# Sums of squares moved behind the turns of the next batch, and its first projection in front of the third and fourth output tile

## The edit

On TensorE the sums of squares move behind all four turns of the next batch. There TensorE also waits for all of the turned rows, high and low parts, and does the next batch's first projection (f of unit 0) before output tiles 2 and 3, instead of after them. VectorE takes the low parts of all four chunks ahead of the mean square and the first two additions. ScalarE takes its first measuring pass of the boundary after the fourth chunk instead of after the second.

```diff
+            def forget(u):
+                wait(pe, keep_done, u)
+                wait(pe, gate_done, u)
+                project(ps_f, 0, u % C).then_inc(f_done, 1)
+
             def units(b):
...
-                    wait(pe, keep_done, u)
-                    wait(pe, gate_done, u)
-                    project(ps_f, 0, e).then_inc(f_done, 1)
+                    if first(b) or e > 0:
+                        forget(u)
...
                 out_chunks(b - 1, 1, range(C - 1))
-                square_sums(b - 1)
                 out_chunks(b - 1, 0, (C - 1,))
                 turn_x(b, 2)
                 out_chunks(b - 1, 1, (C - 1,))
                 turn_x(b, 3)
+                square_sums(b - 1)
+                pe.wait_ge(xT_hi, C * (b + 1))
+                pe.wait_ge(xT_lo, C * (b + 1))
+                forget(C * b)
                 out_project(b - 1, 2)
                 out_project(b - 1, 3)
...
                     act.activation(xT[:, 0, c, :], turned(b, c)[:, :], ACT.Copy).then_inc(xT_hi, 1)
-                    if c == 1 and b == 1:
+                    if c == C - 1 and b == 1:
                         measure_ctx(1)
-                    elif c == 1:
+                    elif c == C - 1:
                         measure(7 * (b - 1), 7 * (b - 1) + 5)
...
                 low_x(b, 0)
                 low_x(b, 1)
+                low_x(b, 2)
+                low_x(b, 3)
                 mean_square(b - 1)
                 residual(b - 1, 0)
-                low_x(b, 2)
                 residual(b - 1, 1)
-                low_x(b, 3)
                 stats_of_x1(b - 1, 0)
```

## The computation

```python
x = x + hgrn(layernorm(x))                   # the change lies here
x = x + class_experts(layernorm(x))
x = x + top2_of_8_experts(layernorm(x))

def hgrn(x):
    i, f, g = x @ Wi.T, x @ Wf.T, x @ Wg.T
    gate = sigmoid(f)
    o = scan(gate, silu(i) * (1 - gate))     # o[t] = gate[t] * o[t-1] + input[t]
    rms = rsqrt(mean(g * g) + EPS)
    return (g * rms * gnorm * o * sigmoid(o)) @ Wo.T
```

## Where the time went without the edit

| | |
|---|---|
| median of 3 runs | 688.59 us (685.23 to 689.3) |
| the profiled execution's own time | 687.39 us |
| its span | 685.6 us |
| TensorE busy | 594.9 us (87%) |
| VectorE busy | 441.9 us (64%) |
| ScalarE busy | 299.4 us (44%) |
| GpSimd busy | 221.0 us (32%) |

### One profiled run, no edit

The page is one execution under the profiler, slowest core; times in us unless marked ns, Lnnn a source line. Parts: engine busy times, 40 slices in busy tenths (PEclk is TensorE's granted clock), DMA queues, the critical chain, the costliest instruction groups (busy, mean ns, idle before and its releaser), DMA issues.

```text
span 685.6 us, 9931 instructions
## 1 busy us (share of the span) xinstructions
PE 594.9 (87%) x3084; PEld 383.4 (56%) x3084; DVE 441.9 (64%) x761; ACT 299.4 (44%) x424; POOL 221.0 (32%) x219
## 2 busy tenths in 40 slices
PE   2986998999899799999997703899999999999981
PEld 2864877787777556555654502455555555555540
DVE  6798488778789567776674497355555555555550
ACT  4635566656654267766765300233232233232320
POOL 2011111101203235555643314034444434443331
PEclk9999899899999999999999955999999999999996
DMA  8863544834303846777781531054444555444532
GB/s 300 320 241 123 198 176 175 312 148 163 119 31 113 311 168 236 280 264 280 268 292 65 193 143 44 19 92 90 81 84 86 93 94 88 82 82 89 93 62 31
DMA packets 46576, 105.03 MB, mean 153 GB/s; under 512 B 4864, under 2 KB 4864, under 8 KB 46272
## 3 DMA queue, kind: packets, MB, share of 16 engines
q0 software_dynamic: 14512, 40.38, 24.1%
q1 hardware_dynamic: 24624, 49.34, 20.2%
q10 hardware_dynamic: 7392, 14.68, 5.9%
HBM read 74.76 MB, written 29.62 MB: 152 GB/s over the span
## 4 chain that ended last, share of the span: by engine, by line
PE 61%; DVE 21%; ACT 6%; DMA 5%; issue 4%; POOL 1%; SPq 0%; DVEq 0%; ACTq 0%; POOLq 0%
PE bank L579 17%; PE bank L580 16%; PE bank L581 16%; PE bank L718 7%; DVE scan_state L1093 3%; DMA x_rows_dram<-x_norm,row_of_slot 2%; PE bank L737 2%; DVE scan_state L1096 2%; DVE scan_input L1087 2%; DVE scan_state L1100 2%; DVE scan_input L1084 2%; DVE mixed_T L1103 2%; ACT sigmoid_o L925 1%; DMA out_rows<-y_rows,row_of_slot 1%; DMA attn_raw<-in_wfT 1%
## 5 line engine op out<-in xcount | busy, mean ns | idle before, releaser
L557 POOL DMA_INDIRECT out_rows<-y_rows,row_of_slot x39 | 61.8, 1586 | 139.9 <-DVE y_rows L1649 115.2
L579 PE MATMUL bank<-x_norm_T,attn_w 128*128 128x512 f32 x192 | 76.7, 399 | 8.4 <-ACT g_squared L933 4.4
L580 PE MATMUL bank<-x_norm_T,attn_w 128*128 128x512 f32 x192 | 75.5, 393 | 0.0
L581 PE MATMUL bank<-x_norm_T,attn_w 128*128 128x512 f32 x192 | 75.3, 392 | 0.0
L1031 ACT ACTIVATE hidden<-hidden_pre 128x512 f32<-128x512 f32 x39 | 24.5, 629 | 112.0 <-DVE hidden_pre L1640 112.0
L579 PE MATMUL bank<-expert_w,x_T 128*128 x156 | 59.8, 383 | 2.2 <-DVE x_T L1634 2.1
L579 PE MATMUL bank<-expert_w,hidden_T 128*128 x156 | 59.1, 379 | 1.8 <-DVE hidden_T L1653 1.8
L580 PE MATMUL bank<-expert_w,x_T 128*128 x156 | 59.6, 382 | 0.0
L581 PE MATMUL bank<-expert_w,x_T 128*128 x156 | 59.6, 382 | 0.0
L580 PE MATMUL bank<-expert_w,hidden_T 128*128 x156 | 59.1, 379 | 0.0
L581 PE MATMUL bank<-expert_w,hidden_T 128*128 x156 | 59.1, 379 | 0.0
(11 more groups left out here) (267 smaller groups left out, 1380.7 us busy)
## 6 DMA issues: line engine op xcount, KB each, us to landing
to_measure<-in_expert_w ACTq DMA_DIRECT2D x14, 1024.0 KB, 5.4
raw<-in_expert_w SPq DMA_DIRECT2D x10, 1024.0 KB, 5.6
ctx_stage<-in_expert_w SPq DMA_DIRECT2D x6, 1024.0 KB, 5.4
attn_raw<-in_ctxT SPq DMA_DIRECT2D x4, 1024.0 KB, 13.2
x_residual<-in_x SPq DMA_DIRECT2D x16, 256.0 KB, 4.3
x_rows_dram<-x_residual SPq DMA_DIRECT2D x16, 256.0 KB, 4.4
fc_bias_rows<-in_fc_b SPq DMA_DIRECT2D x2, 2048.0 KB, 10.8
x_norm<-in_x SPq DMA_DIRECT2D x3, 1024.0 KB, 5.8
```

The costliest lines, as they stand in the source:

```text
L557: pool.indirect_dma_start(out=out, out_offset=bass.IndirectOffsetOnAxis(ap=row3[:, j:j + 1], axis=0), in_=yb[:, j % 2, :], in_offset=None, ...
L579: pe.matmul(dst, lhs_lo, rhs[0], start=(n == 0), stop=False)
L580: pe.matmul(dst, lhs_hi, rhs[0], start=False, stop=False)
L581: return pe.matmul(dst, lhs_hi, rhs[1], start=False, stop=last)
```

## Forecast, written ahead of the run

TensorE's gapless chain at a boundary was taken as the bound, its work only reordered. 2 x (0.5 + 1.4) = 3.8 us, less 1 for the clock, was written 688.6 + 2.9 = 691.5 us; 8 in 10 between 687 and 696.

## On the chip

The kernel now needs 0.71% more time.

With the change the kernel takes 693.09 us (median of 22 runs, 688.07 to 696.61), before 687.41 us (median of 22, 684.6 to 692.09). The ratio is 1.0071, with a 95% interval of 1.0048 to 1.0093: slower by 0.7%, 4.9 us of 687.4. Every ratio here compares means of the runs in the faster of two states that executions of one kernel fall into, so it need not be the ratio of the medians, which lie 5.7 us apart.

What follows compares the result with a forecast made beforehand.

Steps and rivals of the forecast that it cites:

- VectorE's tail: Ahead of third and fourth batch: addition, statistics, four splits end 2.7 us nearer the first unit, slack 1.33: 1.4 us lost each.
- No loss ahead of the second batch: Boundary ahead of the second batch: VectorE's slack is 3.90 us and there are no splits, so nothing is lost.
- TensorE's idle time: TensorE at boundaries ahead of the third and fourth batch: 0.5 us of added idle at each.
- a later start: TensorE starts with output chunk 3, needing VectorE's low part at 121.42; sums could start at 120.92: 0.5 us idle.
- the wait for the turned rows: After the last turn: about 1.4 us on ScalarE and VectorE, covered by the sums (1.53 us) or leaving 0.3 us.
- The low clock: TensorE at the boundary: lower clock maybe a little shorter, fewer small products following the idle stretch; 1 us taken off.
- the next unit starts sooner only if an idle stretch of TensorE goes: TensorE's boundary chain, 120.92 to past 138.02 us: work only reordered, no idle stretch within, so no earlier unit.
- The sum: Boundaries ahead of third and fourth batch: 2 x (0.5 + 1.4) = 3.8 us slower at most, before 1 us off.
- The strongest rival: Moved projection's 12 matmuls take about twice 0.23 us at three boundaries: some 7 us more, 698.5 us; over 1% slower: 0.13.

## Afterwards

### Why the time rose by less than one per cent, and which steps of the prediction held

The kernel became slower by 4.9 us (ratio 1.0071, 1.0048 to 1.0093). That is inside the range that was given, and more than the 2.9 us that was forecast, which lies just under the interval (3.3 to 6.4 us). The main cause: the moved projection puts the fourth output tile 2.7 us closer to the next batch's first unit, VectorE's work behind that tile (addition, statistics, four splits) no longer ends in time, and the first unit starts 1.31 us late at two boundaries. Beside it stand new idle stretches of TensorE, 3.3 us at like clocks; in the traces a shorter low clock gave 3.0 us of that back.

- **VectorE's tail: held.** The prediction took 2.7 us less time against a slack of 1.33 us, so 1.4 us lost at each of two boundaries. The trace shows 1.31 us at each: VectorE's product with i started 1.94 us after the start of ScalarE's sigmoid of i, where it was 0.63. Two runs carry it. With the splits moved ahead of the third tile's addition, and TensorE's new order kept, the ratio to the kernel before was 1.0014 (0.998 to 1.0049). With TensorE's old order, and the four splits done twice, it was 1.0053 (1.002 to 1.0086). So the tail by itself is worth 3.7 us (1.4 to 5.9), and without it 1.0 us (-1.4 to 3.4) is left of the loss. These are results of 12 executions each; in the one trace of either run the clock and the later stages, which differ by several us, outweigh the tail's 2.7 us. The Trainium skill, PSUM — Partial Sum Buffer, section "Engine vs sequencer instructions", has VectorE's queue as strict FIFO; by that the unit can't pass the splits, and the trace agrees: the product began at 138.78 us, as they ended, though its input from ScalarE was ready at 137.44 (136.84 + 0.60).
- **No loss ahead of the second batch: held for VectorE.** It still stood idle for 1.18 us in front of the first unit there, 2.7 us less than the 3.90 before. TensorE's bare wait, below, fell there too.
- **TensorE's idle time: mis-sized.** The prediction took 0.5 us at two boundaries for a later start. For the wait for the turned rows it allowed at most 0.3 us, which it left out of its sum, as it costed the sums of squares that cover it at the low clock, 1.53 us; ahead of the fourth batch the trace of the kernel before has them at 1.05. They ran at the full clock, 0.79 us of the chain, so 0.67 us of the wait lay bare, at all three boundaries. The later start was 0.64 us at two. At like clocks (0.92 or 0.91) the sigmoid of i came 0.64, 1.28 and 1.36 us later than with TensorE's old order: 20.16, 20.01 and 20.07 us after the last product with g, against 19.52 and 18.73 in the run with the splits done twice and 18.71 before. That is 3.3 us, where 1.0 was taken. At the full clock it is less: ahead of the fourth batch 0.78 us, 18.52 us with the splits moved ahead against 17.74 with them done twice, as the old order itself then waited 0.41 us for an addition.
- **The low clock: mis-sized, the other way.** 1 us was taken off for a shorter low clock. In both traces of the changed kernel the granted clock at the first two boundaries was 0.92, in both of the kernel before 0.84, which is worth 1.44 and 1.58 us: 3.0 us. The reason that was given, fewer small products behind the idle stretch, is not borne out: TensorE's old order had 0.92 there too in the run with the splits done twice, at the first boundary before that run did anything else than the kernel before. So the gain does not belong to the change alone; why the stretches differ is left open. The prediction also held that the next unit starts sooner only if an idle stretch of TensorE goes. That missed the clock: the first boundary became 0.8 us shorter, though no idle stretch went.
- **The sum.** At the boundaries: 2 x 1.31 = 2.6 us by VectorE, 3.3 by TensorE, 3.0 back by the clock, 2.9 us net, as the traces show (61.87 us before, 64.75 after; 61.87 and 64.69 in second traces). The two errors nearly cancel, so that these 2.9 us equal the forecast is luck. (By its own terms, 3.8 - 1, the forecast should have read 2.8.) At clocks near 0.92 the loss is 5.9 us, more than the 3.8 us that the prediction gave as the most; the 4.9 us of the many runs lie between 2.9 and 5.9. The 2.0 us between the traces' 2.9 and the runs' 4.9 are not assigned: the later stages, the same in both programs, took 460.4 and 464.0 us in two executions after, and 460.2 and 461.1 before.
- **The strongest rival, that late sums hold the clock down through the moved projection: fell.** That projection ran at 0.23 us a matmul. (The rival was priced at 7 us; 12 matmuls of 0.23 us more at three boundaries are 8.3.)

What the two parts of the change do for each other was not in the prediction. With the projection alone moved the kernel took 697.1 us (688.8 before, ratio 1.0112): TensorE stood idle for 1.5 to 2.2 us in front of it, until the turned rows were there. With the sums alone moved it took 704.0 us (ratio 1.0222): the third output tile waits 2.7 us for the mean square and the first addition, and the clock falls behind that wait at two boundaries. Together they cover most of each other's waits, and what remains is slower than the order before, which had no such wait.

### What to carry to other kernels

At a given clock, reordering an engine that has no idle stretch inside the chain can't make its last result come sooner. Ask what each result in the middle now comes later for, and compare that with the idle time printed in front of its consumer: 2.7 us later against 1.33 us of slack was the loss here, to a tenth. Work that is not urgent (the splits) goes ahead of an engine's wait, not behind the last thing that the next stage needs. Cost a filler at both clocks when it is to cover a wait: the sums of squares took 1.53 us of the chain at a granted clock of 0.63 and 0.79 us at the full one, and the wait was 1.46 us (0.79 + 0.67).

### What the runs showed of the hardware that was not expected

TensorE's old order ran through the same boundary, the first one, at a granted clock of 0.84 in two executions and of 0.92 in a third, in which nothing was changed up to there. The changed order ran through the second and the third at 0.92 in two executions, and at 1.00 in the one with the splits moved ahead. Each such step was worth 1.4 to 1.6 us of about 20. Whole executions of one kernel spread over 7.5 us (684.6 to 692.09 before, 22 runs) and 8.5 us after. A single trace of a change worth 5 us therefore shows which waits moved, and only many runs show the sum.
